# One transformer block: another order of the instructions in the attention loop

## The diff under test

The same entries stand in another order in the lists of TensorE, ScalarE and VectorE for the six steps of the loop. GpSimd's list and the lists of the tail stay.

```diff
-PE_STEP = [("S", 0), ("Q", 0), ("Q", 1), ("V", 0), ("Q", 2), ("T", 0), ("T", 1), ("G", 0),
-           ("Q", 3), ("O", 0), ("O", 1), ("S", 1), ("V", 1), ("P", 0), ("Q", 4), ("X", 0),
-           ("X", 1), ("G", 1), ("Q", 5), ("T", 2), ("W", 0), ("W", 1), ("V", 2), ("T", 3),
-           ("Q", 6), ("O", 2), ("O", 3), ("G", 2), ("Q", 7), ("X", 2), ("X", 3), ("V", 3),
+PE_STEP = [("S", 0), ("Q", 0), ("Q", 1), ("V", 0), ("G", 0), ("Q", 2), ("T", 0), ("Q", 3),
+           ("T", 1), ("O", 0), ("O", 1), ("S", 1), ("V", 1), ("P", 0), ("Q", 4), ("G", 1),
+           ("Q", 5), ("X", 0), ("X", 1), ("T", 2), ("V", 2), ("W", 0), ("W", 1), ("G", 2),
+           ("Q", 6), ("T", 3), ("O", 2), ("O", 3), ("Q", 7), ("X", 2), ("X", 3), ("V", 3),
            ("W", 2), ("W", 3)]
 
-ACT_STEP = [("A", 0), ("E", 0), ("E", 1), ("V", 0), ("T", 0), ("T", 1), ("GH", 0), ("O", 0), ("O", 1),
-            ("V", 1), ("E", 2), ("X", 0), ("X", 1), ("E", 3), ("PH", 0), ("GH", 1), ("T", 2),
+ACT_STEP = [("A", 0), ("E", 0), ("E", 1), ("V", 0), ("T", 0), ("GH", 0), ("T", 1), ("O", 0), ("O", 1),
+            ("V", 1), ("E", 2), ("E", 3), ("X", 0), ("X", 1), ("T", 2), ("PH", 0), ("GH", 1),
             ("V", 2), ("T", 3), ("O", 2), ("O", 3), ("GH", 2), ("X", 2), ("X", 3), ("V", 3),
             ("GR", 0)]
 
-DVE_STEP = [("M", 0), ("M", 1), ("QA", 0), ("QA", 1), ("QA", 2), ("G", 0), ("N", 0), ("N", 1),
-            ("QA", 3), ("M", 2), ("M", 3), ("P", 0), ("QA", 4), ("XL", 0), ("XL", 1), ("G", 1),
-            ("QA", 5), ("W", 0), ("N", 2), ("W", 1), ("N", 3), ("QA", 6), ("G", 2), ("QA", 7),
+DVE_STEP = [("M", 0), ("M", 1), ("QA", 0), ("QA", 1), ("G", 0), ("QA", 2), ("N", 0), ("N", 1),
+            ("QA", 3), ("M", 2), ("M", 3), ("P", 0), ("QA", 4), ("G", 1), ("QA", 5), ("N", 2),
+            ("XL", 0), ("XL", 1), ("W", 0), ("N", 3), ("W", 1), ("G", 2), ("QA", 6), ("QA", 7),
             ("XL", 2), ("XL", 3), ("W", 2), ("W", 3)]
```

## The program it belongs to

```python
x = x + ga * attn(layernorm(x) * (1 + ca) + sa)     # x: 1024 tokens x 256
x = x + gb * ffn(layernorm(x) * (1 + cb) + sb)      # 8 experts, top 2, and a shared one

def attn(x):                                        # 16 heads of 128, window of 64 keys
    h = x * rsqrt(mean(x * x) + eps) * norm_w
    Q, K, V = (h @ W.T + h @ A.T @ B.T / 16 for W, A, B in ...)     # low rank part: 16
    Q, K = rope(Q), rope(K)
    P = softmax(Q @ K.T / sqrt(128) + mask)
    out = P @ V
    return x + out @ wo.T + out @ oA.T @ oB.T / 16
```

## The kernel as it stood

| | |
|---|---|
| time, median of 3 runs | 477.54 us (477.02 to 478.32) |
| the profiled execution's own time | 476.65 us |
| its span, first to last instruction | 474.6 us |
| TensorE (PE) busy | 436.9 us, 92% of the span |
| VectorE (DVE), ScalarE (ACT), GpSimd (POOL) busy | 60%, 53%, 49% |
| granted TensorE clock, mean over the span | 0.971 of full speed |
| busy in the 36 us from 228 to 264 us, about one step | PE 35.73, DVE 23.51, ACT 20.46, POOL 19.14 us |
| waits of PE from 90 to 300 us | 2.6 us for the exponentials (2 times, at most 1.7), 1.8 us for low parts of the output (6 times, at most 0.5) |

### Profiler output for the unedited kernel

The page is one execution under the profiler, slowest core; times in us unless marked ns, Lnnn a source line. Parts: engine busy times, 40 slices in busy tenths (PEclk is TensorE's granted clock), DMA queues, the critical chain, the costliest instruction groups (busy, mean ns, idle before and its releaser), DMA issues.

```text
span 474.6 us, 10327 instructions
## 1 busy us (share of the span) xinstructions
PE 436.9 (92%) x3813; PEld 383.0 (81%) x3815; DVE 284.5 (60%) x525; ACT 250.4 (53%) x691; POOL 232.3 (49%) x179
## 2 busy tenths in 40 slices
PE   3499799999999999999999997877999999999994
PEld 1388689889889888888889886767987888888884
DVE  3977746666666666566566556636666454554453
ACT  3432556466566466566466455575666545544441
POOL 0079797555555555555555526201245565555541
PEclk9589979999999999999999999997999999999999
DMA  8820330510510510520520310061023333333311
GB/s 243 311 69 29 90 118 2 142 67 1 137 67 0 134 71 0 127 77 0 122 83 0 84 40 0 3 180 48 1 78 95 101 115 109 94 108 93 101 55 45
DMA packets 17336, 38.45 MB, mean 81 GB/s; under 512 B 2400, under 2 KB 8672, under 8 KB 16864
## 3 DMA queue, kind: packets, MB, share of 16 engines
q1 hardware_dynamic: 17168, 38.13, 27.4%
q10 hardware_dynamic: 144, 0.00, 0.0%
HBM read 29.21 MB, written 1.05 MB: 64 GB/s over the span
## 4 chain that ended last, share of the span: by engine, by line
PE 71%; DVE 12%; POOL 6%; ACT 5%; issue 4%; DMA 1%; SPq 0%; DVEq 0%; ACTq 0%; POOLq 0%
PE bank L1096 45%; PE bank L1352 7%; PE bank L1272 6%; PE bank L1244 6%; PE bank L1255 3%; DVE o_lo L954 2%; PE bank L1284 1%; ACT probs L664 1%; PE bank L1337 1%; POOL w_lo L276 1%; PE bank L1114 1%; DVE small L764 1%; DMA x_sb<-in_x 1%; DVE rot_a L818 1%; DVE rot_b L816 1%
## 5 line engine op out<-in xcount | busy, mean ns | idle before, releaser
L1096 PE MATMUL bank<-hi_t,w_hi 128*128 128x512 f32 x240 | 97.5, 406 | 3.0 <-issue 3.0
L1096 PE MATMUL bank<-lo_t,w_hi 128*128 128x512 f32 x240 | 95.2, 397 | 0.0
L1096 PE MATMUL bank<-hi_t,w_lo 128*128 128x512 f32 x240 | 94.6, 394 | 0.0
L506 POOL TENSOR_TENSOR w_lo<-w_raw,w_hi 128x640 fp32r<-128x640 f32 x28 | 44.2, 1579 | 65.4 <-ACT w_hi L644 65.3
L664 ACT ACTIVATE probs<-probs,neg_max 128x128 f32<-128x128 f32 x128 | 49.5, 391 | 30.5 <-DVE neg_max L945 30.5
L1096 PEld LDWEIGHTS bank<-hi_t,w_hi 128*128 128x128 f32 x240 | 45.9, 191 | 12.0 <-issue 4.7
L276 POOL TENSOR_TENSOR w_lo<-w_raw,w_hi 128x512 fp32r<-128x512 f32 x23 | 29.7, 1290 | 52.2 <-ACT w_hi L564 25.5
L1096 PEld LDWEIGHTS bank<-hi_t,w_lo 128*128 128x128 f32 x240 | 45.7, 190 | 10.3
L1096 PEld LDWEIGHTS bank<-lo_t,w_hi 128*128 128x128 f32 x240 | 46.1, 192 | 6.7
L581 ACT ACTIVATE v_sb<-bank 128x512 f32<-128x512 f32 x32 | 18.9, 592 | 52.6 <-PE bank L1096 52.6
L1096 PE MATMUL bank<-wo_hi,o_hi 128*128 128x256 f32 x128 | 38.7, 302 | 6.5 <-DVE o_lo L954 6.5
(11 more groups left out here) (147 smaller groups left out, 1171.5 us busy)
## 6 DMA issues: line engine op xcount, KB each, us to landing
w_raw<-in_w_up SPq DMA_DIRECT2D x28, 320.0 KB, 2.9
w_raw<-in_w_qkv SPq DMA_DIRECT2D x8, 768.0 KB, 6.1
v_off<-v_sb SPq DMA_DIRECT2D x7, 512.0 KB, 6.0
wo_raw<-in_w_down SPq DMA_DIRECT2D x28, 128.0 KB, 2.0
lora_raw<-in_lora_pairs SPq DMA_DIRECT2D x9, 384.0 KB, 4.5
v_off<-v_sb SPq DMA_DIRECT2D x7, 448.0 KB, 4.0
wo_raw<-in_w_o SPq DMA_DIRECT2D x8, 256.0 KB, 6.0
v_off<-in_w_mod SPq DMA_DIRECT2D x2, 512.0 KB, 4.9
```

Of the source, the lines that this page charges most:

```text
L506: pool.tensor_tensor(out=w_lo[:, s % 2, 0, 0:UPW], in0=raw_up(s), in1=w_hi[:, s % 2, 0, 0:UPW].bitcast(f32), op=ALU.subtract) \
L1096: last = pe.matmul(dst, lhs(a, at), rhs(b, at), start=n == 1, stop=n == 3 * len(contraction), **more)
```

## On the chip

The kernel now needs 0.88% more time.

The kernel after takes 481.02 us (median of 13 runs, 479.20 to 484.57); beside it the kernel before takes 477.34 us (13 runs, 476.95 to 478.32). The ratio is 1.0088, with a 95% interval of 1.0067 to 1.0110: slower by 3.7 us at the median. Single runs now spread over 5.4 us instead of 1.4.

What follows compares the result with a forecast made beforehand. TensorE was taken to bound the loop's 35.8 us steps; a 0.4 us wait minus 0.15 us saved gives 0.25 us a step, 1.5 us over six steps: 479.0 us, range 476.6 to 480.8.

Steps and rivals of the forecast that it cites:

- Wait of 0.4 us a step: On TensorE ahead of output projection W0: low parts move back 1.9 us, W0 only 1.45, opening about 0.4 us a step.
- The later wait for low parts, ahead of W2: On TensorE ahead of W2: hangs on the last projection, which slips too, so it absorbs nothing of W0's wait.
- Savings at TensorE's switches, 0.15 us a step: Products of probabilities and values may get cheaper behind transpositions: 0.05 to 0.25 us a step off, 0.15 as the middle.
- The earlier fold, the ring of four banks and ScalarE's order fit without a wait: In the loop's steps: the earlier fold, the four-bank ring and ScalarE's new order add no wait.

## Afterwards

### Why the prediction was right in direction and wrong in size

**The main cause is the wait ahead of the output projection W0.** The new order on VectorE puts a fold and a turn ahead of the low parts of the attention output, which W0 needs. TensorE is busy nearly all the time in the loop, so the wait goes straight into the time: a step grew from 35.81 to 36.25 us, and six steps give 6 x 0.44 = 2.6 us of the 3.7 us measured. With only the two low parts moved back ahead of the fold, and nothing changed on TensorE, a step took 35.77 us and the kernel 478.90 us instead of 481.02.

**Wait of 0.4 us a step: right.** The prediction moved the low parts back by 1.9 us and W0 by 1.45, and expected nothing later to absorb the difference. In the kernel before W0 already started only 0.15 us behind the end of the low parts, so it had no room; after, a step is 0.44 us longer. The later wait for low parts, ahead of W2, absorbed nothing: 0.27 us before, 0.28 after.

**Savings at TensorE's switches, 0.15 us a step: wrong.** This is the first step of the sum that failed. It supposed that products of probabilities and values get cheaper behind transpositions. They do not: behind four transpositions (0.44 us) they take 1.90 us, and behind a projection, in the kernel before, 1.90 us too. And the 0.2 us that the fold G2 paid behind these products moved on to the projection that now stands in its place, 1.59 us instead of 1.39 to 1.41. With both waits taken out TensorE's new list runs a step in 35.77 us, the old one in 35.81: the new neighbours bring 0.04 us at most, and since W0 waited about 0.1 us for the low parts in the kernel before, and no longer does, they need not bring even that. Without the saving the sum gives 477.5 + 6 x 0.44 = 480.2 us, which lies inside the range; for the rest the next step has to fail as well. The Trainium skill, "TensorEngine Tiling (Array Packing)", Key Properties, says that a change of tiling mode drains the engine. The traces fit that, though they show only the price: the extra 0.2 us stands where products on half the array's columns give way to ones on the whole array, and none stands where fp32 transpositions on the whole array meet fp32r products.

**"The earlier fold, the ring of four banks and ScalarE's order fit without a wait": right for a steady step, wrong for the first.** It was judged from a step in the middle of the loop. In the first step the weights of the third pair land late: the fold could run only at 65.60 us. The new order puts the weights' high part ahead of the copy of the second transposition in ScalarE's list, so that copy, ready at 64.62 us, ran at 66.86. The Trainium skill, "TensorE: Matmul & The Clock Gate", Architectural detail, says that ScalarE and VectorE take their queues strictly in order. The trace agrees for ScalarE: it was idle for 3.02 us, and the copy behind the waiting entry was ready for the last 1.7 of them. Measured from the end of the low rank factors, the first step's second scores came at 9.78 us instead of 8.09, 1.7 us late, and at 7.69 us with the copy alone moved ahead. About 1 us of these 1.7 is the load's own: it took 5.9 us from issue to landing instead of 4.9 before and 4.8 with the copy moved ahead. Why it took longer in the kernels with the stall is not shown.

**What of this stall reaches the time is not settled.** Set against the kernel before beside it, the whole change costs 3.7 us; with the low parts moved back 1.4; with the copy moved back 3.3; with both moved back 0.8. So by the medians the wait ahead of W0 is worth 2.3 to 2.5 us, in line with its 0.44 us a step, the copy 0.4 to 0.6, and 0.8 us are left; intervals of about 1 us to either side let neither the copy nor the rest be told from nothing. Two kernels do not fit the sum. With only the part of the lists up to the second scores changed, so the stall without the waits at W0, the kernel took 480.10 us, 2.6 us above the kernel before. With that part put back and the waits kept it took 483.16 us, although its first step in the profile was restored to 0.04 us: its tail ran 3.6 us longer, part of it at a granted clock of 0.58 instead of 1.00. So the rest, 3.7 - 2.6 = 1.1 us, may come from the stall or from the clock ahead of the loop and in the tail, and no run parts them. Whether the order itself decides where the clock falls stays open too.

**The range, 476.6 to 480.8 us, was too low by 0.2 us at the top.** The sum behind it has no term for a first step unlike the others, nor for a tail that a lower clock can make some microseconds longer.

### What to carry to other kernels

When a list is reordered, follow each entry that moved to the entries behind it in the same list, and ask what they wait for; here what a moved entry held up (0.44 us a step) mattered far more than what its own engine paid for new neighbours (0.04 at most). Do it once for a steady step and once for the first, where loads land late. And compare stages by their own marks in the trace, since a change's stage can be restored exactly while another stage's clock hides it in the total.

### What the runs showed of the hardware

- The granted clock differed between executions where the lists are the same. Ahead of the loop, products of 128x512 went from 0.43 us apart to 0.23 at 26.5 us in the kernel before and at 28.4 us in the one after (7 and 11 products at the slower pace), and in the profiled executions the low rank factors were done anywhere from 57.92 to 59.49 us. The Trainium skill, "TensorE: Matmul & The Clock Gate", What's actually happening, says that the number of slow products at the start varies from run to run of one kernel. These traces fit that, with two kernels that are the same up to there.
- One program gave two times, and with them two mean granted clocks: seven runs at 0.983 have a median of 476.69 us, five at 0.954 one of 482.08 us, 5.4 us apart. The mean clock alone is a rough sign: the kernel before took 477.20 us at 0.985 and 478.12 us at 0.965 (medians of 7 and 11 runs), and in the profile of one of the seven runs the clock reads 1.00 from 12 to 28 us, although products of 128x512 stood 0.43 us apart until 28.3 us. In another program's profile the tail, where TensorE pauses for other engines, was 3.6 us longer, with the clock at 0.58 in a part where it was 1.00 in the kernel before.
- A block of fp32 transpositions costs 0.109 us for each 128x128 and nothing for entry or exit (0.44 us for four, 0.87 for eight); going from products on half the columns to the whole array costs about 0.2 us.
